# Convolution on four 64x64 tiles and a different split of the small scan work, in a four-layer image kernel

### What is the reference?

```python
x = x + _L0_conv_ref(_gn(x), ...)      # layer 0
x = x + _L1_conv_ref(_gn(x), ...)      # layer 1
# each of them (d_inner 256, d_state 16, dt_rank 8):
xc, z = split(x @ W_in)                                      # 256 + 256 channels
xc = silu(depthwise_conv_3x3(xc) + conv_b)
dts, B, C = split(xs @ x_proj)                               # 8 ranks, 16, 16; xs: 4 orders of the pixels
delta = softplus(dts @ dt_proj + dt_bias)
h = exp(delta * A) * h + (delta * u) * B ; y = sum_n(h * C)  # a scan over 4096 pixels, 256 channels x 16 states
y = sum over the 4 orders (y + u * D)
out = (layernorm(y) * ln_w + ln_b) * silu(z) @ W_out
```

### Which lines change?

The convolution on TensorE: the diagonal matrices are now 64x64, for both halves of the channels. Each unit (one half h of the channels, one pair p of chunks) runs for each of the nine taps four 64x64 tiles: two halves of the rows, each on both chunks of the pair. The second chunk's result has its two groups of 64 channels crossed in PSUM, and two activations of 64 partitions put them back. TensorE also takes pair 3 of the other half of the channels, VectorE keeps pairs 0, 1 and 2. ScalarE makes a quarter of the starting output of layer 0.

The scans: of the sets of a step in layer 1, GpSimd builds numbers 0 and 15 (before: 0, 1, 9, 13, 14, 15), ScalarE the others. delta * u is stored in order of time, by one operation of GpSimd for both halves (two in layer 1's column orders, where there were four), and is transposed by 16 matmuls onto 64 partitions each instead of 8 transposes. The bias of delta comes from a row of ones in the matmul, so that Abs and Relu are one activation each for both halves, both at turn 0. VectorE saves the states of layer 1 for two turns at once.

```diff
-            return n % 2 == 1 if p == 0 else ly == 1 and n in (0, 1, 9, 13, 14, 15)
+            return n % 2 == 1 if p == 0 else ly == 1 and n in (0, 15)
...
                 for j in range(4):
                     for h in range(2):
-                        m = e.transpose(ps[:, M0 + j // 2, (j % 2) * 2 * P + h * P:(j % 2) * 2 * P + h * P + P],
-                                        du[:, h, j * P:j * P + P], ident[:, :])
+                        for r in range(2):
+                            at = 2 * P * r + HP * j
+                            m = e.matmul(ps[HP * r:HP * r + HP, M0 + j // 2, (j % 2) * 2 * P + h * P:(j % 2) * 2 * P + h * P + P],
+                                         du[:, h, at:at + HP], ident[:, :], start=True, stop=True)
...
-                e.activation(cr[0:CR + XR, :], ps[0:CR + XR, M0, 0:T // 2], ACT.Copy).then_inc(cr_done, 1)
+                e.activation(cr[0:CR + XR, :], ps[0:CR + XR, M0, 0:T // 2], ACT.Identity, bias=one_row[0:CR + XR, :]).then_inc(cr_done, 1)
...
-                raw = ps[:, M0:M0 + 2, T // 2 * h:T // 2 * h + T // 2]
-                e.activation(tmp[:, h, :].rearrange("p (r t) -> p r t", r=2), raw, ACT.Abs, bias=bias)
-                e.activation(delta[:, p % 2, h, :].rearrange("p (r t) -> p r t", r=2), raw, ACT.Relu, bias=bias).then_inc(ar_done, 1)
+                raw = ps[:, M0:M0 + 2, :].rearrange("p r (h t) -> p h r t", h=2)
+                e.activation(tmp[:, :, :].rearrange("p h (r t) -> p h r t", r=2), raw, ACT.Abs)
+                e.activation(delta[:, p % 2].rearrange("p h (r t) -> p h r t", r=2), raw, ACT.Relu).then_inc(ar_done, 1)
...
                         if late and n == 0:
-                            s.abs_relu(ly, late, 1)
+                            s.abs_relu(late)
...
-                        if prep and n == 15:
-                            s.abs_relu(ly, prep, 0)
...
-                if st.last or ly == 0:
+                if st.last or ly == 0 or n % 2 == 0:
                     return
                 e.wait_ge(scan_done, 2 * i + 2)
-                x = 2 * (i % NHS)
-                e.tensor_reduce(carry[:, 0, 2 * n:2 * n + 2], H[:, x:x + 2, T - 1:T],
+                x = 2 * (i % NHS) - 2
+                e.tensor_reduce(carry[:, 0, 2 * n - 2:2 * n + 2], H[:, x:x + 4, T - 1:T],
                                 axis=mybir.AxisListType.X, op=ALU.add).then_inc(carried, 1)
...
+        by_pe = [(0, 0), (0, 1), (1, 3), (0, 2), (0, 3)]
+        by_dve = [0, 1, 2]
+        turns = [(0, 0), (1, 0), (0, 1), (1, 1), (1, 3), (0, 2), (1, 2), (0, 3)]
...
-            for c in range(NCH):
-                e.wait_ge(pad_done, of(q, 2 * min(c + 1, NCH - 1), 2 * NCH))
-                if c >= 2:
-                    e.wait_ge(silu_done, silu_of(q, 0, c - 2))
+            for n, (h, p) in enumerate(by_pe):
+                e.wait_ge(pad_done, of(q, 2 * min(2 * p + 2, NCH - 1) + h, 2 * NCH))
+                if n >= 2:
+                    e.wait_ge(silu_done, silu_of(q, *by_pe[n - 2]))
+                settled(e)
                 for tap in range(9):
-                    a = ROWS * c + tap // 3
-                    m = e.matmul(ps[:, 6 + c % 2, :], diag[:, tap, :], padv[:, 0, a:a + ROWS, tap % 3:tap % 3 + W],
-                                 start=(tap == 0), stop=(tap == 8))
+                    for r in range(2):
+                        for x in range(2):
+                            c = 2 * p + (x ^ r)
+                            a = ROWS * c + tap // 3
+                            m = e.matmul(ps[HP * x:HP * x + HP, conv_bank(n) + (x ^ r), :], diag[HP * r:HP * r + HP, h, tap, :],
+                                         padv[HP * r:HP * r + HP, h, a:a + ROWS, tap % 3:tap % 3 + W], start=(tap == 0), stop=(tap == 8))
                 m.then_inc(cv_done, 1)
...
+                    silu(h, ROWS * 2 * p, ROWS, ps[:, conv_bank(n), :], w["cb"][:, h:h + 1])
+                    for x in range(2):
+                        to = slice(HP * (1 - x), HP * (1 - x) + HP)
+                        i = silu(h, ROWS * (2 * p + 1), ROWS, ps[HP * x:HP * x + HP, conv_bank(n) + 1, :], w["cb"][to, h:h + 1], to)
+                    i.then_inc(silu_done, 1)
...
+            if ly == 0:
+                e.wait_ge(silu_done, of(q, len(turns) - 1, len(turns)))
+                e.activation(Y[:, 0, L // 2:L], V[:, 0, L // 2:L], ACT.Copy, scale=dall[:, 0:1])
```

More of the change, by code:

```diff
@@ L27 @@
 ROWS = T // W
-XR = 40
+XR = 41
 HP = P // 2
@@ L66, in program @@
         group_mean = sb("group_mean", [P, P])
+        one_row = sb("one_row", [P, 1])
         mean256 = sb("mean256", [P, 1])
@@ L76, in program @@
                 wx=sb(f"wx{n}", [P, kk, 2, XR]), wdt=sb(f"wdt{n}", [CR + XR, kk, DI]),
-                dtb=sb(f"dtb{n}", [P, kk, 2]), na=sb(f"na{n}", [P, kk, NGR, NQ]),
+                na=sb(f"na{n}", [P, kk, NGR, NQ]),
                 dd=sb(f"dd{n}", [P, kk, 2]), dsum=sb(f"dsum{n}", [P, 2, 2]),
@@ L125, in program @@
         xn = region("G", 2 * T).rearrange("p (n t) -> p n t", t=T)
-        diag = region("a", 9 * P).rearrange("p (a t) -> p a t", a=9)
+        diag = region("a", 2 * 9 * HP).rearrange("p (h a t) -> p h a t", h=2, a=9)
         acc = region("H", 4 * T).rearrange("p (b t) -> p b t", b=2)
@@ L337, in turn_b @@
                 e = s.e
-                e.wait_ge(ar_done, 2 * st.p + 2)
+                e.wait_ge(ar_done, st.p + 1)
                 for j in range(4):
@@ L355, in turn_du @@
                 e = s.e
-                e.wait_ge(du_done, 2 * st.it + 2)
+                e.wait_ge(du_done, st.it + 1)
                 e.wait_ge(delta_done, prepped)
@@ L470, in diagonal, with abs_relu @@
                 i.then_inc(d_act, 1)
-            def abs_relu(s, ly, st, h):
+            def abs_relu(s, st):
                 e, p = s.e, st.p
-                bias = lay[ly]["dtb"][:, st.kw, h:h + 1]
                 e.wait_ge(dt_done, p + 1)
-                if h == 0 and p:
+                if p:
                     e.wait_ge(delta_done, p)
-                if h == 0 and p >= 2:
+                if p >= 2:
                     e.wait_ge(rep_done, 64 * (p - 1))
-                raw = ps[:, M0:M0 + 2, T // 2 * h:T // 2 * h + T // 2]
-                e.activation(tmp[:, h, :].rearrange("p (r t) -> p r t", r=2), raw, ACT.Abs, bias=bias)
-                e.activation(delta[:, p % 2, h, :].rearrange("p (r t) -> p r t", r=2), raw, ACT.Relu, bias=bias).then_inc(ar_done, 1)
+                raw = ps[:, M0:M0 + 2, :].rearrange("p r (h t) -> p h r t", h=2)
+                e.activation(tmp[:, :, :].rearrange("p h (r t) -> p h r t", r=2), raw, ACT.Abs)
+                e.activation(delta[:, p % 2].rearrange("p h (r t) -> p h r t", r=2), raw, ACT.Relu).then_inc(ar_done, 1)
             def exp(s, st):
                 e, p = s.e, st.p
-                e.wait_ge(ar_done, 2 * p + 2)
+                e.wait_ge(ar_done, p + 1)
                 e.activation(tmp[:, :, :], tmp[:, :, :], ACT.Exp, scale=-1.0).then_inc(ex_done, 1)
@@ L534, in run @@
                 s.copy_rows(its[0])
-                s.abs_relu(ly, its[0], 0)
-                s.abs_relu(ly, its[0], 1)
+                s.abs_relu(its[0])
                 s.copy_b(its[0])
@@ L549, in run @@
                     s.copy_rows(its[1])
-                    s.abs_relu(ly, its[1], 0)
                 for st in its:
@@ L614, in saved @@
                 it, n = i // NS, i % NS
-                return sum(NS for x in s.its[:it] if not x.last) + (0 if s.its[it].last else n + 1)
+                return sum(s.kept for x in s.its[:it] if not x.last) + (0 if s.its[it].last else (n + 1 if s.kept == NS else n // 2 + 1))
             def keep_state(s, ly, st, n):
                 e, i = s.e, st.it * NS + n
-                if st.last or ly == 0:
+                if st.last or ly == 0 or n % 2 == 0:
                     return
                 e.wait_ge(scan_done, 2 * i + 2)
-                x = 2 * (i % NHS)
-                e.tensor_reduce(carry[:, 0, 2 * n:2 * n + 2], H[:, x:x + 2, T - 1:T],
+                x = 2 * (i % NHS) - 2
+                e.tensor_reduce(carry[:, 0, 2 * n - 2:2 * n + 2], H[:, x:x + 4, T - 1:T],
                                 axis=mybir.AxisListType.X, op=ALU.add).then_inc(carried, 1)
@@ L641, in run @@
                 its = s.its = plan(ly)
+                s.kept = NS if ly == 0 else NS // 2
                 s.softplus_max(its[0])
@@ L674, in inputs @@
                     e.wait_ge(dut_ps, it)
[L675 to L686, removed]
-                        if ly == 0 and st.back:
-                            u = u[:, ::-1, ::-1, ::-1]
-                        i = e.tensor_tensor(o, d, u, ALU.mult)
-                    i.then_inc(du_done, 1)
+                d, o = delta[:, st.p % 2], du[:, :, :]
+                if ly == 1 and st.k % 2:
+                    for h in range(2):
+                        i = e.tensor_tensor(o[:, h, :].rearrange("p (g w h) -> p g w h", g=2, w=16),
```

(86 more changed lines are left out.)

3 lines of the change are left out of this document (removed).

### What does the profiler show before the change?

The page is one execution under the profiler, slowest core; times in us unless marked ns, Lnnn a source line. Parts: engine busy times, 40 slices in busy tenths (PEclk is TensorE's granted clock), DMA queues, the critical chain, the costliest instruction groups (busy, mean ns, idle before and its releaser), DMA issues. The chain is left out here.

```text
span 18314.5 us, 706197 instructions
## 1 busy us (share of the span) xinstructions
PE 14934.4 (82%) x316868; PEld 8018.6 (44%) x316868; DVE 12320.7 (67%) x13376; ACT 13849.4 (76%) x23399; POOL 11188.3 (61%) x5861
## 2 busy tenths in 40 slices
PE   8888988777888898777888898877788888877777
PEld 4554554223554455323455455422355445532333
DVE  8997998103998899411899799810399889941133
ACT  5775887996775788799577688799677578879933
POOL 7995998001996999300699599800299699930000
PEclk9999999888999999988999999988899999998877
DMA  1121222000221222000112122200022122200033
GB/s 54 61 63 50 72 73 59 1 1 24 62 62 47 70 73 73 23 1 1 56 61 62 50 73 73 59 1 1 25 62 62 47 70 73 73 23 1 1 120 125
DMA packets 490166, 908.52 MB, mean 50 GB/s; under 512 B 87345, under 2 KB 94145, under 8 KB 483537
## 3 DMA queue, kind: packets, MB, share of 16 engines
q1 hardware_dynamic: 487120, 863.20, 15.7%
HBM read 656.29 MB, written 38.80 MB: 38 GB/s over the span
## 5 line engine op out<-in xcount | busy, mean ns | idle before, releaser
L711 POOL TENSOR_TENSOR arena<-xT,arena 128x1024 f32<-128x1024 f32 x4096 | 9804.8, 2534 | 95.6 <-DVE xT L609 88.7
L609 DVE TENSOR_TENSOR_SCAN xT<-arena,ps 128x512 f32<-128x512 f32 x7168 | 8615.7, 1264 | 262.2 <-ACT arena L529 76.8
L529 ACT ACTIVATE arena<-arena,na 128x512 f32<-128x512 f32 x8192 | 5780.3, 718 | 2405.1 <-DVE xT L609 2308.3
L383 PEld LDWEIGHTS ps<-arena 64*64 64x64 f32 x262144 | 4372.7, 138 | 3962.0 <-DVE xT L609 2423.3
L383 PE MATMUL ps<-arena 64*64 64x64 f32 x262144 | 4944.7, 225 | 1074.0 <-DVE xT L609 992.3
L405 PE MATMUL ps<-arena,pair 128*64 128x512 f32 x16384 | 4339.0, 627 | 237.3 <-POOL arena L711 232.3
L1209 ACT ACTIVATE arena<-V,arena 128x1536 f32<-128x1536 f32 (+42 forms) x3072 | 4099.9, 1428 | 82.2 <-PE ps L1171 81.4
L1171 PE MATMUL ps<-arena,w2pick 128*32 128x512 f32 (+3 forms) x18432 | 2362.7, 655 | 1216.6 <-ACT arena L1199 746.3
L1234 DVE COPY arena<-ps 128x512 f32<-128x512 f32 (+2 forms) x576 | 356.6, 644 | 3603.8 <-PE ps L1147 3603.8
L1259 POOL TENSOR_SCALAR_AFFINE_SELECT arena<-arena 128x128 f32<-128x128 f32 x128 | 37.4, 292 | 4479.6 <-ACT arena L1199 4479.6
L1171 PEld LDWEIGHTS ps<-arena,w2pick 128*32 128x32 f32 x18432 | 585.4, 123 | 2797.1 <-issue 1213.5
(11 more groups left out here) (220 smaller groups left out, 10065.6 us busy)
## 6 DMA issues: line engine op xcount, KB each, us to landing
arena<-c_rows_dram SPq DMA_DIRECT2D x4096, 128.0 KB, 2.9
arena<-arena SPq DMA_DIRECT2D x640, 256.0 KB
arena<-in_u_dram SPq DMA_DIRECT2D x64, 1024.0 KB, 7.4
residual_dram<-xT SPq DMA_DIRECT2D x10, 2048.0 KB, 6.3
xT<-residual_dram SPq DMA_DIRECT2D x48, 256.0 KB, 5.0
xT<-in_xT_dram SPq DMA_DIRECT2D x4, 2048.0 KB, 8.4
xT<-in_xT_dram SPq DMA_DIRECT2D x32, 256.0 KB, 4.8
xT<-residual_dram SPq DMA_DIRECT2D x4, 2048.0 KB, 7.7
```

The source lines that it names most:

```text
L383: m = e.matmul(b[HP * x:HP * x + HP, u, at:at + HP], duT[HP * r:HP * r + HP, it % 2, j, g * HP:g * HP + HP], D[HP * r:HP * r + HP, 2 * q + ...
L529: e.activation(decay[:, j % NA, :], turned(d) if st.turn_b else d, ACT.Exp, scale=w["na"][:, st.kw, g, q:q + 1]).then_inc(a_ready, 1)
L609: e.tensor_tensor_scan(H[:, 2 * (i % NHS) + h, :], decay[:, j % NA, :], b_pair(i)[:, h, :], first, ALU.mult, ALU.add).then_inc(scan_done, 1)
L711: e.tensor_tensor(G[:, 2 * (i % NGS):2 * (i % NGS) + 2, :], H[:, 2 * (i % NHS):2 * (i % NHS) + 2, :], c.to_broadcast([P, 2, T]), ALU.mult) ...
```

### How long did it take before?

| | |
|---|---|
| median of 3 runs | 18330.21 us (18327.27 to 18349.21) |
| the profiled execution | 18316.22 us |
| its span | 18314.5 us |
| TensorE matmul busy | 14934.4 us (82%) |
| VectorE busy | 12320.7 us (67%) |
| ScalarE busy | 13849.4 us (76%) |
| GpSimd busy | 11188.3 us (61%) |

### Did it help?

Faster: a run takes 1.2% less time than it did.

The changed kernel takes 18120.08 us (median of 3 runs, 18109.4 to 18120.47) against 18330.21 us: 210 us less, ratio 0.9881, 95% interval 0.9858 to 0.9903. The forecast was 440 us less. The profiled execution has a span of 18118.1 us.

What follows compares the result with a forecast made beforehand. TensorE was taken to set a front's end and VectorE (42.2 us) to bound layer 1's step, landing at 43.6 us. 18,330 less 160 (fronts) and 280 (layer 1) gave 17,890 us, range 17,770 to 18,070.

Steps and rivals of the forecast that it cites:

- the forecast for layer 1: Scans of layer 1: a step falls from 45.8 to 43.6 us; 128 steps give 280 us.
- The convolution was to take 42 us instead of 62: Front on TensorE: 360 instructions of 512 columns on 64x64 tiles take 42 us, 20 us less a front.
- the work behind it to stay even: Front after the convolution: three activations evict the last unit, ScalarE shares the start of the output; about even.
- eight fronts to give 160 us: All eight fronts together: 160 us less, from a convolution 20 us shorter in each.
- The factor of 2.85: Convolution tiles: present 64-column tiles run 2.85 at once; at that rate it takes 54 us, long columns nearer 38.7 us.
- four sets at 1.13 us: Layer 1 step: four sets leave GpSimd, 4.5 us or somewhat less, and cost ScalarE 4.2 us.
- halved state copies worth 1 us a step: Layer 1 step: half the 0.13 us state copies take about 1 us from VectorE.
- Layer 0 was to give almost nothing: Scans of layer 0: almost no gain, as VectorE is already at 98%.
- Merging the operations on delta * u: Layer 1 step: merged du operations take about 1 us from GpSimd.
- The strongest way to the other side: Fronts: long-column tiles don't overlap, 155 us a front, adding 744 us, near 18,790 us; slower by any way 0.03.
- The milder loss named: Head of a step: ScalarE's burst (joined Abs and Relu, Exp, Ln, Square) starves the scans; layer 1 gives only 100 us.

### Why was the prediction wrong?

The forecast was 440 us less (17,890 us), and the kernel became 210 us faster (18120.08 against 18330.21 us, ratio 0.9881, interval 0.9858 to 0.9903). The main cause of the gap of 230 us: the cost of turning delta * u by 16 matmuls instead of 8 transposes was left out. TensorE then needs 2.0 us instead of 1.1 us for it, in one block, in each of the 256 steps. With delta * u as before and everything else of the change in place the kernel took 17960.42 us, 160 us less than the changed one. With the 16 matmuls put into that kernel and nothing else it took 18096.09 us: 136 us more by the medians, 127 us by the ratios to the kernel before. So most of the 160 us are TensorE's. Of the other 70 us, 67 are the forecast for layer 1, which was too high (280 us, where 213 came with delta * u as before).

- The convolution was to take 42 us instead of 62, the work behind it to stay even, eight fronts to give 160 us. The mechanism was right, and cautious about the tiles: 360 records of 512 columns on 64x64 tiles took 38.86 us, 108 ns each against 430 ns on the full array. The factor of 2.85, read off tiles with 64 columns, was no guide for long ones. That the sum came out so near was partly luck: the convolution gave 23.1 us a front, 185 us in all, but from the starts of the fronts to the first scans only 147 us arrived in the changed kernel and 159 us with delta * u as before, so the work behind it was not even. The fronts alone made the kernel 140 us faster.
- Moving four sets a step, with the smaller edits, was to bring a step of layer 1 from 45.8 to 43.6 us, 280 us in all. The mechanism was right and the size too large: alone the line that moves the sets made the kernel 222 us faster (18107.85 us), the waits of VectorE for GpSimd fell from 55 to 5 us in 1300 us of layer 1, and a step went from 45.6 to 43.9 us. With the smaller edits besides, and delta * u as before, it took 43.9 us as well, and layer 1 gave 213 us of the 280. Two terms of the sum were read from mean durations of records that overlap: four sets at 1.13 us, where the next operation of GpSimd started 0.58 us after one, and halved state copies worth 1 us a step, where each copy puts two scans only 0.03 us further apart, 0.3 us a step. In the changed kernel a step took 44.4 us.
- Layer 0 was to give almost nothing, because VectorE was already at 98%. This is the step that failed, and not by size only: layer 0 became 91 us slower over four images (5011 to 5102 us). Merging the operations on delta * u was booked as 1 us off GpSimd, and what it made TensorE do instead was booked nowhere. TensorE was busy 89% of layer 0, yet it needs 2.1 us for the inputs and sums of a turn, and a turn of the scans lasts 2.36 us (two at 1.18 us). So 0.9 us more is the slack of three to four turns, and TensorE can only run ahead by one turn, since the scan inputs have two buffers. On the kernel before, where nothing else was changed, the 16 matmuls alone cost 91 us (18420.8 us), 71 of them in layer 0.
- The strongest way to the other side, long columns on tiles that don't overlap, did not happen (38.86 us against 155). The milder loss named, that one joined Abs and Relu at the head of a step makes ScalarE starve the scans, did not show either: with these joined, but delta * u as before, layer 0 took 1254 us an image (1253 us before the change) and layer 1 1361 us (1414 us).

Why 0.9 us on an engine with a tenth of its time idle costs 0.7 us of a step: in part because the work comes in one piece. Right behind it in TensorE's order are the inputs of the next scans, and the added waits of the scans lie one, two and four turns behind the block: 9.9 us there in 600 us of layer 0, where the kernel before had 0.5 us. Split over two turns, 8 matmuls each, the same work made the kernel take 18046.21 us, 74 us less than in one block. So close to half of the loss is bunching. That the rest is the sum of the work is argued, not shown: no run reduced it without changing which instructions turn the data.

The Trainium skill, "TensorEngine Tiling (Array Packing)", section Restrictions, says that column tiling disables the transpose mode for FP32 input. By that rule a piece turned onto 64 partitions of its own, as the change does it, has to be a matmul. The traces bear on it only in part: the transposes on the full array left 8 records for 8 operations, the 16 matmuls onto 64 partitions left 32, two for each, like the other float32 matmuls. No run here has a transpose onto 64 partitions, and none tries another way to turn the new layout. The same page's section Theoretical Speedup gives up to 2x where one dimension is at most 64; with both at 64 the convolution here ran 430 / 108 = 4.0 times as fast per record.

What stays open: whether GpSimd's single operation on delta * u costs anything (18120.08 us with it, 18096.09 us with the several operations of before, 24 us apart, inside the intervals). Also the waits of VectorE for ScalarE's decays, in 600 us of layer 0: 2.5 us before, 7.7 us in the changed kernel, but 1.3 us with the 16 matmuls alone. So about 20 of the 91 us that layer 0 lost appear only where the matmuls and the rest of the change come together, and no run says why. And the fronts alone save 153 us before the first scans and 140 us of the whole; 11 us of the difference lie in longer scans, for no reason shown.

### What carries over to other kernels?

When an edit merges work on one engine by changing a layout, price what every reader of that layout must now do, in records of the engine that reads it. Compare an engine's load with the shortest period it must keep (here one turn of 2.36 us with two buffers), not with its share of busy time over a stage: at 89% busy there was no room for 0.9 us. A piece longer than the slack of a turn is better cut and spread over turns, which gave back 74 us here. Price an operation by how far apart its neighbours start with and without it, not by its mean duration. The fastest kernel here is the changed one with its delta * u part put back, 17960.42 us.

### What did the runs show of the hardware?

Four 64x64 tiles in float32 with 512 columns ran at 108 ns a record where the full array took 430 ns, 3.98 of 4 at once. The 64-column records of the scans come to 18.9 ns each, against 13.4 ns if a fourth of 430 x 64 / 512 = 54 ns is reckoned. GpSimd's records mislead when they overlap: a set showed 1130 ns while GpSimd was always busy, and 662 ns when it had gaps, and in the crowded stretch GpSimd's next operation started 580 ns after one. VectorE's do so too: a reduction that saves 4 columns showed 134 ns, one of 2 columns 130 ns, so the size hardly counts, but one of them between two scans moved their starts apart by only 32 ns (1187 to 1219 ns).
